# Splitting the last of four scaling groups in two in an eight-core graph attention kernel

### What does this kernel compute?

```python
def ref(x, adj, Wf, bf, Wg, bg, W, bW):     # x: 3327 x 512, adj: 3327 x 3327
    f = x @ Wf + bf
    g = x @ Wg + bg
    e = relu(f @ g.T)
    scores = where(adj > 0, e, -9e15)
    attention = softmax(scores, axis=1)
    return layernorm(x + attention @ (x @ W + bW))
```

### What does the change do?

The last group of x, pairs 6 to 12, becomes two: pairs 6 to 8 (pieces 6 and 7) and pairs 9 to 12 (pieces 8 and 9). The fourth join, in unit 4, now holds only VectorE's maxima, and its scale is written ahead of the eviction of unit 3. A fifth join is laid in the middle of unit 7, in the bank of unit 8; VectorE makes its bound behind the eviction of unit 6 and its scale behind the eviction of unit 7, and unit 8 waits until the bank has been read. ScalarE's two sums of squares move from behind the signs of units 1 and 2 to behind the signs of unit 3 and the split of pair 7; the signs of units 1 and 6 move ahead of the splits of pairs 3 and 9.

```diff
--- before.py
+++ after.py
@@ -52,12 +52,12 @@
     assert T * P < 2 ** 12
 
     XPIECES = [(0, 2), (2, 4), (4, 6), (6, 8), (8, 10), (10, 12), (12, 14), (14, 18), (18, 22), (22, T)]
-    XGROUPS = [(0, 2), (2, 3), (3, 6), (6, len(XPIECES))]
+    XGROUPS = [(0, 2), (2, 3), (3, 6), (6, 8), (8, len(XPIECES))]
     NX, NG = len(XPIECES), len(XGROUPS)
     ACT_PIECES = 8
     GROUP_PAIRS = [XPIECES[b - 1][1] // 2 for _, b in XGROUPS]
 
-    X_JOINS, W_JOIN, NJ = (0, 1, 2, 3), 4, 5
+    X_JOINS, W_JOIN, NJ = (0, 1, 2, 3, 4), 5, 6
     ADJ_RING, SIGN_RING, V_RING, E_RING, SLOTS = 4, 3, 4, 6, 3
     END_GROUPS = (4, 2, 2)
     END_TILES = sum(END_GROUPS)
@@ -248,7 +248,7 @@
             return flat.rearrange("p (t n) -> p t n", n=512 if hi - lo == NQ else 256)[:, 0:n, 0:hi - lo]
 
         JOIN_PARTS = ([(2, 0, 1), (3, 1, 5)], [(1, 0, 1)], [(1, 0, 1)], [(slot_bank(5), 0, 1)],
-                      [(slot_bank(FULL), 0, 1)])
+                      [(slot_bank(8), 0, 1)], [(slot_bank(FULL), 0, 1)])
 
         U_FREE = [max(u for u in range(NU) if slot_bank(u) <= bank < slot_bank(u) + max(units[u][1] // 2, 1)) + 1
                   if bank not in M_BANK else NU for bank in U_BANKS]
@@ -536,22 +536,22 @@
             edge_sign(0)
             act.wait_ge(nb_done, 1)
             nc.scalar.copy(nb[:, :], ps[:, NB_BANK, 0:NQ]).then_inc(nb_ready, 1)
+            edge_sign(1)
             x_split(3)
-            edge_sign(1)
-            x_bound(ACT_PIECES)
             x_split(4)
             edge_sign(2)
-            x_bound(ACT_PIECES + 1)
             x_split(5)
             edge_sign(3)
+            x_bound(ACT_PIECES)
+            x_split(6)
             edge_sign(4)
-            act.wait_ge(x_bounds, NX - ACT_PIECES)
-            x_split(6)
             x_split(7)
+            x_bound(ACT_PIECES + 1)
             edge_sign(5)
             x_split(8)
+            edge_sign(6)
+            act.wait_ge(x_bounds, NX - ACT_PIECES)
             x_split(9)
-            edge_sign(6)
             x_split(10)
             edge_sign(7)
             x_split(11)
@@ -820,22 +820,26 @@
                     scale_of(sW, mW).then_inc(w_scaled, 1)
                 if u == FULL:
                     raise_top(u - 1)
-                evacuate(u)
                 if u == 3:
                     x_group(3)
                     unscale(kX[3], sQ, sX[3])
+                evacuate(u)
+                if u == 6:
+                    x_peak(4)
+                if u == 7:
+                    x_group(4)
+                    unscale(kX[4], sQ, sX[4])
                     nc.vector.tensor_reduce(col(sV), sc[:, sX[0]:sX[0] + NG], AX.X, ALU.min).then_inc(v_scale_ready, 1)
                 if u > 2 and u != FULL:
                     raise_top(u - 1)
                 mask(u)
-                if u == 2:
-                    x_peak(3)
                 if u in (1, 2):
                     raise_top(u - 1)
                 if u == 0:
                     x_max(6)
                 if u == 1:
-                    x_max(7)
+                    link(x_max(7))
+                    x_peak(3)
                 if u in (3, 4, 5):
                     w_max(u - 3)
                 if u == 6:
@@ -1134,7 +1138,13 @@
                 elif u == 5:
                     pe.wait_ge(peak_joined, X_JOINS[3] + 1)
                     scores(u)
+                elif u == 7:
+                    scores(u, 0, 1)
+                    pe.wait_ge(masked, 8 - SLOTS + 1)
+                    lay_peak(X_JOINS[4])
+                    scores(u, 1)
                 elif u == FULL - 1:
+                    pe.wait_ge(peak_joined, X_JOINS[4] + 1)
                     scores(u, 0, 1)
                     pe.wait_ge(masked, FULL - SLOTS + 1)
                     lay_peak(W_JOIN)
```

### What did one profiled run look like?

The page is one execution under the profiler, slowest core; times in us unless marked ns, Lnnn a source line. Parts: engine busy times, 40 slices in busy tenths (PEclk is TensorE's granted clock), DMA queues, the critical chain, the costliest instruction groups (busy, mean ns, idle before and its releaser), DMA issues.

```text
span 157.9 us, 2817 instructions; the slowest of 8 cores (155.9 to 157.9 us)
## 1 busy us (share of the span) xinstructions
PE 148.7 (94%) x1059; PEld 107.7 (68%) x1059; DVE 133.7 (85%) x230; ACT 113.9 (72%) x145; POOL 74.3 (47%) x54
## 2 busy tenths in 40 slices
PE   7989999999999999999999999999999999999960
PEld 7758897455544455589999989899855555564430
DVE  1258969899999999989969999999999999972872
ACT  4047989678997999999989688989699593121041
POOL 1027995972255578777770553399000006700121
PEclk9999999999999999999999999999999999999997
DMA  3999999999999952431650996430030000000014
GB/s 119 211 266 354 311 308 339 338 308 346 328 314 314 308 197 54 166 112 18 188 194 3 185 325 177 137 123 9 4 105 28 2 0 4 0 0 0 2 66 149
DMA packets 8077, 25.31 MB, mean 160 GB/s; under 512 B 896, under 2 KB 1024, under 8 KB 7936
## 3 DMA queue, kind: packets, MB, share of 16 engines
q1 hardware_dynamic: 8016, 25.11, 51.6%
q10 hardware_dynamic: 48, 0.03, 0.1%
HBM read 24.29 MB, written 0.85 MB: 159 GB/s over the span
## 4 chain that ended last, share of the span: by engine, by line
PE 53%; DVE 25%; DMA 7%; issue 5%; ACT 3%; SPq 2%; POOL 2%; POOLq 0%; DVEq 0%; ACTq 0%
PE ps L1102 9%; PE ps L1104 9%; PE ps L1103 9%; DMA S<-WgT 7%; PE ps L1069 6%; PE ps L1065 6%; PE ps L1066 6%; PE ps L1190 5%; DVE ps L743 4%; DVE stats L618 3%; PE ps L1026 3%; DVE S L798 2%; DVE S L751 2%; DVE ps L765 2%; DVE S L792 2%
## 5 line engine op out<-in xcount | busy, mean ns | idle before, releaser
L1102 PE MATMUL ps<-S,V 128*128 128x208 f16 (+1 forms) x152 | 43.3, 285 | 0.4 <-DVE S L798 0.4
L1104 PE MATMUL ps<-S,V 128*128 128x208 f16 (+1 forms) x152 | 43.2, 284 | 0.0
L1103 PE MATMUL ps<-S,V 128*128 128x208 f16 (+1 forms) x152 | 43.2, 284 | 0.0
L1065 PE MATMUL ps<-qs,xs 128*128 128x416 f16 (+1 forms) x136 | 40.6, 299 | 0.8 <-POOL xs L398 0.5
L1069 PE MATMUL ps<-qs,xs 128*128 128x416 f16 (+1 forms) x136 | 40.6, 299 | 0.3 <-DVE qs L654 0.3
L1066 PE MATMUL ps<-qs,xs 128*128 128x416 f16 (+1 forms) x136 | 40.6, 298 | 0.0
L398 POOL TENSOR_TENSOR xs<-V,xs 128x1024 f16<-128x1024 f32 x12 | 25.6, 2136 | 15.8 <-ACT xs L446 15.8
L407 POOL TENSOR_TENSOR V<-v,V 128x1024 f16<-128x1024 f32 x8 | 17.3, 2164 | 14.9 <-ACT V L468 14.9
L1102 PEld LDWEIGHTS ps<-S,V 128*128 128x128 f16 x152 | 14.9, 98 | 5.8 <-DVE S L798 1.5
L1065 PEld LDWEIGHTS ps<-qs,xs 128*128 128x128 f16 x136 | 13.3, 98 | 7.0 <-POOL xs L398 1.4
L1069 PEld LDWEIGHTS ps<-qs,xs 128*128 128x128 f16 x136 | 13.3, 98 | 6.9 <-DVE qs L654 1.6
(11 more groups left out here) (115 smaller groups left out, 260.1 us busy)
## 6 DMA issues: line engine op xcount, KB each, us to landing
v<-x_nat SPq DMA_DIRECT2D x13, 512.0 KB, 4.3
adj_t<-adjT SPq DMA_DIRECT2D x13, 416.0 KB, 9.3
V<-xT SPq DMA_DIRECT2D x7, 512.0 KB, 15.1
V<-xT SPq DMA_DIRECT2D x3, 1024.0 KB, 20.8
S<-fq SPq DMA_DIRECT2D x4, 465.0 KB, 7.7
S<-WgT SPq DMA_DIRECT2D x4, 256.0 KB, 11.3
W_n<-W SPq DMA_DIRECT2D x1, 1024.0 KB, 21.0
xs<-x_rows SPq DMA_DIRECT2D x3, 256.0 KB, 4.2
```

The source lines that it names most:

```text
L1065: nc.tensor.matmul(dst[:, j, :], x_hi, q_high, start=(k == 0), stop=False)
L1102: nc.tensor.matmul(dst, x_hi, w_hi, start=(t == 0 and lo == 0), stop=False)
L1103: nc.tensor.matmul(dst, x_hi, w_lo, start=False, stop=False)
L1104: last = nc.tensor.matmul(dst, x_lo, w_hi, start=False, stop=(t == T - 1))
```

### What were the times without the change?

| | us |
|---|---|
| time, median of 3 runs | 158.99 (158.85 to 159.09) |
| the profiled execution's own time | 159.69 |
| its span on the slowest core | 157.9 |
| TensorE (PE) busy | 148.7 (94%) |
| VectorE (DVE) busy | 133.7 (85%) |
| ScalarE (ACT) busy | 113.9 (72%) |
| GpSimd (POOL) busy | 74.3 (47%) |
| GpSimd's low half of a pair (L398), mean of one | 2.136 |

### What did the forecast say?

The prediction took the tensor engine to set the pace: +4.7 us at unit 9 and +1.0 us behind ScalarE's queue, +5.7 us in sum, gave 164.7 us, range 162.8 to 166.8 us.

### What happened to the run time?

The kernel now needs 4.1% more time.

The changed kernel takes 165.54 us (median of 10 runs), the kernel before 158.98 us: a ratio of 1.0406, with a 95% interval of 1.0384 to 1.0428. It is 4% slower, by about 6.6 us. The profiled execution took 165.39 us, with a span of 163.6 us on the slowest core, core 5, which is also the slowest core in the profile of before.

The account below looks back on a forecast made before the run.

Parts of the forecast that it names:

- unit 9 later by 4.7 us: TensorE's unit 9 needs pairs 9 and 10, so it starts at about 73 us instead of 68.32 us, 4.7 us lost.
- ScalarE's late queue: ScalarE's queue behind pair 9 is 8 us late, less one sign of 0.9 us; this adds about 1 us.
- the wait for pair 6: TensorE's 0.5 us wait for GpSimd's low half goes, as pair 6 comes about a microsecond earlier; swallowed by the later wait.
- The fifth scale: VectorE makes it behind unit 7's eviction (1.1 us) and the join (0.85 us): 66.0 us at the earliest, taken as 66.5 us.
- The 0.5 us that were added for the lay: The peak's lay in mid unit 7 waits for VectorE behind unit 6's eviction: 0.5 us more, scale at 66.5 us.
- nothing is given back behind the exponent: Behind the first exponent and first attention product, the tensor engine has no idle time to give back.
- The prediction had put the exponent 7.25 us later: ScalarE's first exponent moves from 82.25 us to about 89.5 us, and the first attention product with it.

### Why was the prediction right?

The main cause of the 6.6 us is that pairs 9 to 12 wait for a scale that VectorE can't make before it has evicted unit 7. With these pairs scaled by the fourth group's scale, and all else as changed, the median span of a core (of those with a mean granted clock above 0.97) fell from 162.7 to 158.3 us; the kernel before has 156.4 us. With the fifth join two units earlier it fell to 157.3 us.

The forecast was a sum: unit 9 later by 4.7 us, and 1 us more for ScalarE's late queue behind it. Times "on the clock of before" have 0.74 us added, by which the changed kernel's profiled execution was ahead of the other from the start.

- That the wait for pair 6 goes was right: the 0.5 us that TensorE waited for GpSimd's low half is not in the profile after. The split of pair 6 starts 1.8 us earlier (49.1 us on the clock of before, where it was 50.88 us); about 1 us was forecast.
- The fifth scale was put at 66.5 us; it came out at 65.27 us, 66.0 us on the clock of before. The eviction took 1.09 us and the join 0.84 us from 64.43 us (before 1.08 and 0.83 us). The 0.5 us that were added for the lay did not appear in the scale.
- The start of unit 9 was put 4.7 us later, by two splits of ScalarE and one low half of GpSimd behind the scale; it was 4.8 us later. That the two agree so closely is partly luck. The 0.5 us too much at the scale made up for terms that were too small: from the scale to the end of the low half it was 6.7 us where 6.3 us were put, and unit 9 started 0.3 us behind that. Also the start before was read from the chain as 68.32 us and was 68.16 us in the timeline.
- The profile names another wait for unit 9, the join of W behind the mask of unit 7, whose signs stood behind the same two splits in ScalarE's queue (VectorE idle 3.86 us for them). The prediction had not seen this chain, but for the start of unit 9 it is no further cause: with those signs moved ahead unit 9 started only 0.2 us sooner and the kernel took 165.51 us, because the low half of pair 10 alone holds unit 9 nearly as long.
- The Trainium skill's PSUM page (PSUM — Partial Sum Buffer, Engine vs sequencer instructions) says that the queues of ScalarE, VectorE and GpSimd are strict FIFO; the trace agrees: the signs of unit 7 came out at 69.63 us, behind both splits, although ScalarE had been idle for 6.01 us ahead of these.
- The wait at the lay in the middle of unit 7 was put at 0.5 us and was 1.34 us. Unit 8's wait for the join, 1.57 us, was not in the sum at all. Neither moved the end of the sum: VectorE was busy up to 63.50 us and could not have evicted unit 7 sooner, and unit 9 waits for the splits in any case. Both waits are still there, and the span is 1.9 us over the kernel before, when the scale holds nobody up.
- That ScalarE's late queue adds to the loss behind unit 9 was right, its size was not: put at 1 us, it measured 1.8 us (15.88 us from unit 9 to the first exponent, before 14.09 us). ScalarE ran without a gap from the first split behind the late scale, at 65.37 us, to the first exponent at 88.08 us, and before it had one sign more (0.9 us) and 0.42 us of idle time in the same stretch. So the split of pair 9, 8.0 us late, makes the first exponent 6.6 us late; on all eight cores it came 15.87 or 15.88 us behind the start of unit 9, whether TensorE's clock fell there or not. The prediction had put the exponent 7.25 us later, which does not fit its own sum of 5.7 us with nothing given back behind it.
- That nothing is given back behind the exponent came out on the slowest core by two effects that cancel. In the profiled execution, on the three cores whose clock stayed at 1.00, the stretch from the exponent to the end is 74.9 us, before 75.6 to 75.8 us, so 0.7 us is given back; on the five where the granted clock fell it is 75.4 to 75.6 us.
- That fall of the granted clock, to 0.51 (its lower level of 1.2 GHz) for 3.5 us behind TensorE's idle 2.74 us ahead of unit 9, was not foreseen. Its 1.7 us on TensorE are mostly hidden: with 14 products in the idle time the clock stayed at 1.00 and unit 9 ran at full speed, yet the first exponent came 15.87 us behind the start of unit 9 and the span fell by 0.5 us only. TensorE, sooner through its units, waited 0.8 us for a maximum and 0.6 us for weights.

So 164.7 us fell short of 165.54 us by 0.1 us at unit 9 and 0.8 us in ScalarE's queue; the 0.7 us given back and the 0.6 us of the clock, both missing from the sum, nearly cancel.

What stays open is how the 0.9 us divide that the extra join costs when it is early: TensorE's waits there (0.7 us for the join of W ahead of unit 9, 0.5 us ahead of the fifth join's lay, 0.4 us for the peak of W) were only read, and no single one of them was taken away. Which of the stages behind the first exponent makes up the 0.7 us is open too.

### What carries over to other kernels?

A scale that is made in the middle of an in-order queue can come no sooner than the work ahead of it in that queue: find the last thing it stands behind (here the eviction of unit 7), add the whole chain to the first consumer (two splits and a low half, 6.7 us from the scale), and compare that with when the consumer is due. Here the split freed the first part of the group of a wait of 0.5 us and held up the second part by 4.8 us. Follow the late scale down every queue that it feeds, too: unit 9 was 4.8 us late, but the first exponent, at the end of ScalarE's queue, was 6.6 us late, and that was the loss. And where two conditions meet within 0.2 us, the wait that the profile names is only the later of them.

### What was not expected of the hardware?

With the same wait of 2.7 us ahead of unit 9, some cores of the changed kernel's profiled execution fell to the lower clock and some did not. The windows of core 7 and of core 5 there, PE alone (us, busy, PEclk, DMA share, GB/s); core 7 comes first:

```profile
72.20:75.70 3.50, 3.50 (x42) 1.00 0.51 139
...
72.20:75.70 3.50, 3.50 (x21) 0.51 0.52 163
```

In the same 3.5 us core 7 starts 42 products and core 5 21. Core 7 began unit 9 at 71.11 us, 1.1 us sooner, and its clock was 1.00 from there on as well. The Trainium skill's page "TensorE: Matmul & The Clock Gate" (What's actually happening) puts it so: "the default state is throttled, and activity releases the throttle"; the traces agree so far as the clock of this stretch was low only behind idle time, and it was 1.00 when the same time was filled with products. Why five of the eight cores fell behind the same wait and three did not, no run here shows.
